# A retention layer with a ternary feed-forward network: weight tiles rounded and clipped in mid-slot, and a new order of the opening

## What was changed

- The clips of a tile now work in place in its staging buffer (`wmk` goes), and the state is scaled in place (`Sm` goes); a sixth `wst` buffer takes their room and `Eb[2]` no longer stages weights.
- Rounding on ScalarE: of the four tiles of a slot, three are rounded between the decay of the next chunk and the K unload (`round_mid`), one at the slot's end (`round_end`). The clips on VectorE: two in the middle, after the state is scaled (`clip_mid`), two at the end, on tiles rounded earlier (`clip_end`). The stores and reloads of SyncE move with them.
- The opening: all 8 tiles of Wk are loaded ahead of the third input; K is projected after the third input's transposes, by turns into `KO` and `AY`; the gates of pair 0 follow chunks 0 and 1; the first four Q/V projections stand ahead of the sixth input's transposes.
- Four of the eight tiles of Wo are centred and cast in the opening instead of slot 0.
- The first Q/V projection of a slot stands ahead of the next pair's gates.

```diff
@@ -102,10 +102,9 @@
...
     xnT = [sb1("xnT%d" % i, [128, 8 * PT], BF16) for i in range(3)]
-    wst = [sb1("wst%d" % i, [128, 1024], F32) for i in range(5)]
+    wst = [sb1("wst%d" % i, [128, 1024], F32) for i in range(6)]
     xin = [sb1("xin0", [128, D], F32), sb1("xin1", [128, D], F32)]
     ksq = sb1("ksq", [128, D], F32)
-    wmk = sb1("wmk", [128, 1024], BF16)
     wqo = [sb1("wqo%d" % i, [128, 1024], F8) for i in range(4)]
...
@@ -295,7 +293,15 @@
...
     sum_at = {c: list(range(5 * (c - 1), min(64, 5 * c))) for c in range(1, 14)}
-    quant_at = {c: list(range(4 * (c - 14), 4 * (c - 13))) for c in range(14, 30)}
+    Q0, Q1 = 14, 29
+    round_mid, round_end, clip_mid, clip_end = {}, {}, {}, {}
+    for c in range(Q0, Q1 + 1):
+        n = 4 * (c - Q0)
+        round_mid[c] = list(range(max(0, n - 1), n + 2))
+        round_end[c] = [n + 2] if c < Q1 else [n + 2, n + 3]
+        clip_mid[c] = list(range(max(0, n - 2), n))
+        clip_end[c] = [n, n + 1] if c < Q1 else list(range(n, n + 4))
...
@@ -313,7 +319,11 @@
...
-    stage = wst + [Eb[2]]
+    stage = wst
+    def k_bank(c):
+        return AY if c in (1, 3) else KO
...
@@ -378,40 +388,42 @@
...
-            q.dma_start(wst[k % 5][:], fw_src(k % 64)).then_inc(fw_in[k % 5], 16)
+            q.dma_start(wst[k % 6][:], fw_src(k % 64)).then_inc(fw_in[k % 6], 16)
...
                 q.wait_ge(fw_abs_s, n - n // 4)
-            load_fw(n + 5)
+            load_fw(n + 6)
...
             q.dma_start(fw_dst(n), wqo[n % 4][:]).then_inc(wqo_st[n % 4], 16)
-            if n + 5 < 64:
-                load_fw(64 + n + 5)
+            if n + 6 < 64:
+                load_fw(64 + n + 6)
...
         load_x(1)
-        load_w(0, 6)
+        load_w(0, 8)
         load_x(2)
-        load_w(6, 8)
+        load_w(8, 12)
         load_x(3)
-        load_w(8, 16)
+        load_w(12, 16)
         load_x(4)
-        load_w(16, 24)
+        load_w(16, 20)
         load_x(5)
+        load_w(20, 26)
         load_x(6)
...
         spread_e(0)
+        spread_e(1)
         spread_p(0)
-        spread_e(1)
         spread_p(1)
-        load_w(24, 32)
+        load_w(26, 32)
         load_x(7)
         load_x(8)
         def load_w2(j):
...
@@ -425,8 +437,6 @@
...
                 next_tile(n)
-            for n in quant_at.get(c - 1, []):
-                put_tile(n)
             if 1 <= c and c + 8 < NTT:
...
@@ -435,20 +445,23 @@
...
                 store_gates(c // 2 + 1)
+            if c + 2 < NTT:
+                spread_e(c + 2)
             if c == 0:
...
                 q.wait_ge(wcast_s, 20)
-            if c + 2 < NTT:
-                spread_e(c + 2)
-            if c == 0:
-                for k in range(5):
+                for k in range(6):
                     load_fw(k)
...
                             ).then_inc(x2_st[(c - 1) % 2], 16)
+            for n in clip_end.get(c - 1, []):
+                put_tile(n)
             if c + 2 < NTT:
                 spread_p(c + 2)
+            for n in clip_mid.get(c, []):
+                put_tile(n)
             if c == NTT - 2:
...
@@ -559,8 +572,8 @@
...
             e.wait_ge(t_free, xt_at(c))
-            if c:
-                e.wait_ge(kred_done, min(c, 4))
+            if c >= 2:
+                e.wait_ge(kred_done, c - 1 if c < 4 else 4)
             if c >= 5:
...
@@ -606,6 +619,8 @@
...
                     e.wait_ge(yfm_out, c)
+                else:
+                    e.wait_ge(kred_done, 4)
                 e.wait_ge(qv_out, 8 * (c // 2 + 1))
...
@@ -676,17 +691,24 @@
...
         e.wait_ge(const_in, 2 * 16)
-        for c in range(5):
+        for c in range(3):
             in_transposes(c)
...
         k_proj(1)
-        in_transposes(5)
+        in_transposes(3)
         tb += 1
...
         gates(0)
+        in_transposes(4)
+        tb += 1
         k_proj(3)
-        for pc in range(8):
+        for pc in range(4):
+            qv_proj(0, pc)
+            qn += 1
+        in_transposes(5)
+        tb += 1
+        for pc in range(4, 8):
             qv_proj(0, pc)
...
@@ -694,11 +716,12 @@
...
             scores(c, 0)
+            if p + 1 < NP:
+                qv_proj(p + 1, 4 * i)
+                qn += 1
             if i == 0 and p + 1 < NP:
...
             if p + 1 < NP:
-                qv_proj(p + 1, 4 * i)
-                qn += 1
                 qv_proj(p + 1, 4 * i + 1)
...
@@ -850,7 +873,7 @@
...
                                  AX.X, ALU.add))
-            L.done(e.tensor_reduce(ksm[:, lo:lo + 16], KO[:].rearrange("p (h j) -> p h j", j=DK),
+            L.done(e.tensor_reduce(ksm[:, lo:lo + 16], k_bank(c)[:].rearrange("p (h j) -> p h j", j=DK),
                                    AX.X, ALU.add), kred_done)
...
@@ -925,9 +948,10 @@
...
             e.wait_ge(p_in[c % 2], 32 * (c // 2 + 1))
+            e.wait_ge(sbf_done, c)
             L.settle()
             L.done(e.tensor_tensor(
-                Sm[:].rearrange("p (a j) -> p a j", j=DK), Sf[:].rearrange("p (a j) -> p a j", j=DK),
+                Sf[:].rearrange("p (a j) -> p a j", j=DK), Sf[:].rearrange("p (a j) -> p a j", j=DK),
                 row4(Pb[c % 2][:])[:, :, CH - 1:CH].broadcast_to([128, 8, DK]), ALU.mult), sm_done)
...
@@ -937,24 +961,23 @@
...
             else:
-                e.wait_ge(sbf_done, c)
                 L.settle()
-                L.done(e.tensor_tensor(Sf[:], Sm[:], DS[:], ALU.add), sf_done)
+                L.done(e.tensor_tensor(Sf[:], Sf[:], DS[:], ALU.add), sf_done)
         def sum_tile(n):
-            e.wait_ge(fw_in[n % 5], 16 * (n // 5 + 1))
-            L.done(e.tensor_reduce(absacc[:, n:n + 1], wst[n % 5][:], AX.X, ALU.add,
+            e.wait_ge(fw_in[n % 6], 16 * (n // 6 + 1))
+            L.done(e.tensor_reduce(absacc[:, n:n + 1], wst[n % 6][:], AX.X, ALU.add,
                                    apply_absolute_value=True), fw_abs_v)
...
             L.settle()
-            step(e.tensor_scalar(wmk[:], wst[k % 5][:], -BIGM, 1.0, ALU.add, ALU.min))
+            step(e.tensor_scalar(wst[k % 6][:], wst[k % 6][:], -BIGM, 1.0, ALU.add, ALU.min))
             if n >= 4:
...
             L.settle()
-            L.done(e.tensor_scalar(wqo[n % 4][:], wmk[:], -1.0, None, ALU.max, saturate=False), fw_q)
+            L.done(e.tensor_scalar(wqo[n % 4][:], wst[k % 6][:], -1.0, None, ALU.max, saturate=False), fw_q)
...
@@ -1055,30 +1078,54 @@
...
             step(e.tensor_copy(b2g[:, 32 + lo:48 + lo], glb[:, 48:64]))
-        casts = {1: (0, 4), 2: (4, 8), 3: (8, 16), 4: (16, 24)}
-        for c in range(5):
-            ln_in_a(c)
-            ln_in_b(c)
-            unload_xT(c)
-            for n in range(*casts.get(c, (0, 0)), 2):
-                cast_w(n)
+        ln_in_a(0)
+        ln_in_a(1)
+        ln_in_b(0)
+        ln_in_b(1)
+        cast_w(0)
+        unload_xT(0)
+        cast_w(2)
+        unload_xT(1)
+        cast_w(4)
+        cast_w(6)
+        ln_in_a(2)
+        cast_w(8)
+        ln_in_b(2)
+        cast_w(10)
+        unload_xT(2)
+        ln_in_a(3)
+        cast_w(12)
+        ln_in_b(3)
+        cast_w(14)
         k_reduce(0)
+        cast_w(16)
+        cast_w(18)
         k_reduce(1)
+        gate_max(0)
+        ln_in_a(4)
+        unload_xT(3)
+        gate_z(0)
+        ln_in_b(4)
+        gate_lr(0)
+        cast_w(20)
+        gate_om(0)
+        cast_w(22)
+        gate_bias(0)
+        k_reduce(2)
         ln_in_a(5)
+        unload_xT(4)
         ln_in_b(5)
-        gate_max(0)
-        gate_z(0)
-        gate_lr(0)
-        gate_om(0)
+        centre_w(24)
+        centre_w(25)
+        k_reduce(3)
+        gate_max(1)
         unload_xT(5)
-        k_reduce(2)
-        gate_bias(0)
-        k_reduce(3)
+        gate_z(1)
         ln_in_a(6)
+        gate_lr(1)
         ln_in_b(6)
-        gate_max(1)
-        gate_z(1)
-        gate_lr(1)
+        centre_w(26)
+        centre_w(27)
         for c in range(NTT + 1):
...
@@ -1109,8 +1156,10 @@
...
                 shrink_state(c)
+            for n in clip_mid.get(c, []):
+                quant_tile(n)
             if c == 0:
-                for n in range(24, 32):
+                for n in range(28, 32):
                     centre_w(n)
...
@@ -1126,11 +1175,9 @@
...
                 ln_in_b(c + 7)
-            for n in quant_at.get(c, [])[:1]:
-                quant_tile(n)
             if nextgate:
                 gate_lr(p + 2)
-            for n in quant_at.get(c, [])[1:]:
+            for n in clip_end.get(c, []):
                 quant_tile(n)
...
@@ -1271,43 +1318,48 @@
...
         e.wait_ge(vec_const, 1)
-        casts = {1: (1, 5), 2: (5, 9), 3: (9, 17), 4: (17, 25)}
-        for c in range(5):
-            ln_in_c(c)
-            for n in range(*casts.get(c, (0, 0)), 2):
-                cast_w(n)
+        ln_in_c(0)
+        ln_in_c(1)
+        for n in (1, 3, 5, 7):
+            cast_w(n)
+        ln_in_c(2)
+        cast_w(9)
+        cast_w(11)
+        ln_in_c(3)
+        cast_w(13)
```

(60 more changed lines are left out.)

## What the kernel has to compute

```python
# layer 0: attention-like recurrence, x is [16, 2048, 1024], H = 16 heads of 64
xn = layernorm(x)
q, k, v = proj(Wq), proj(Wk), proj(Wv)
k = k / max(norm(k), 1e-12)
k_bar = k.mean(axis=-1)
gamma = sigmoid(W_gamma * k_bar + b_gamma); lam = sigmoid(W_lambda * k_bar + b_lambda)
rho = (1 - lam) * gamma
S = rho_t * S + (1 - rho_t) * outer(v_t, k_t);  y_t = q_t @ S      # scan over t
x = x + layernorm(y @ Wo.T)
# feed-forward, 1024 -> 4096 -> 1024, both weights made ternary on the fly
h = layernorm(x, ln1_w, ln1_b)
h = act_quant(h) @ weight_quant(w1).T + b1
h = layernorm(gelu(h), ln2_w, ln2_b)
h = act_quant(h) @ weight_quant(w2).T + b2
x = x + layernorm(h)
# weight_quant(w): s = 1 / clip(mean(|w|), 1e-5); clip(round(w * s), -1, 1) / s
```

## The kernel as it stood

| what | before |
|---|---|
| time, median of 3 runs | 1978.34 us (1977.15 to 1985.39) |
| the profiled execution's own time | 1983.51 us |
| its span on the slowest core | 1981.8 us |
| spans of the 8 cores | 1963.1 to 1981.8 us |
| PE (matmul) busy | 1666.1 us, 84% |
| DVE (VectorE) busy | 1396.8 us, 70% |
| ACT (ScalarE) busy | 1030.1 us, 52% |
| granted TensorE clock, cores | 0.928 to 0.935 |
| `F` matmuls of the second feed-forward product | 464.6 us |
| K projection matmuls (line 573) | 150.5 us, 460 ns each |
| rounding, `s_wst` (line 1212) | 64 of 1.226 us |
| clip, `s_wmk` (line 953) | 64 of 0.694 us |
| clip to fp8, `s_wqo` (line 957) | 64 of about 0.69 us |

### Profiler output for the unedited kernel

One profiled execution on the slowest core, in us unless ns is written; L12 is line 12 of the kernel. 1 busy time (PEld: TensorE's weight loads), 2 busy tenths in 40 slices (PEclk: granted clock), 3 DMA queues, 4 the chain that ended last, 5 costly groups with the idle time before them and its releaser, 6 DMA issues.

```text
span 1981.8 us, 33501 instructions; the slowest of 8 cores (1963.1 to 1981.8 us)
## 1 busy us (share of the span) xinstructions
PE 1666.1 (84%) x11058; PEld 917.3 (46%) x11058; DVE 1396.8 (70%) x2250; ACT 1030.1 (52%) x1812; POOL 154.5 (8%) x201
## 2 busy tenths in 40 slices
PE   0469988986776777665699999999999999999997
PEld 0145655654444444442344454444445444444543
DVE  3357877877677676753587877778787777878774
ACT  2266777876565656651345444454544445454442
POOL 0001111111101011110000000000000000000000
PEclk9789999988888888877799999999999999999998
DMA  7357888885575565669201011010101101010100
GB/s 231 111 181 229 278 284 287 276 278 189 186 235 183 179 215 183 206 162 243 90 22 43 25 40 43 22 43 23 43 22 43 43 23 43 22 44 22 43 22 22
DMA packets 76345, 241.90 MB, mean 122 GB/s; under 512 B 8720, under 2 KB 26256, under 8 KB 71696
## 3 DMA queue, kind: packets, MB, share of 16 engines
q1 hardware_dynamic: 75456, 236.09, 36.5%
q0 software_dynamic: 720, 3.67, 1.4%
HBM read 200.93 MB, written 42.47 MB: 123 GB/s over the span
## 4 chain that ended last, share of the span: by engine, by line
PE 60%; DVE 15%; issue 7%; ACT 7%; DMA 6%; SPq 3%; POOL 1%; DVEq 1%; ACTq 0%; POOLq 0%
PE F L764 22%; PE F1a L746 11%; PE F1b L746 11%; PE KO L573 6%; DVE s_wmk L953 2%; DMA s_E<-lts 2%; DVE s_wqo L957 2%; PE TPb L728 2%; PE TPa L728 2%; SPq L462 2%; PE QBa L588 2%; ACT s_E L1250 2%; ACT s_wst L1212 1%; PE F1a L750 1%; PE F1b L750 1%
## 5 line engine op out<-in xcount | busy, mean ns | idle before, releaser
L764 PE MATMUL F<-s_w2r,s_qhfm 128*128 128x512 fp8e4 x2048 | 464.6, 380 | 0.5 <-ACT s_qhfm L1354 0.5
L764 PEld LDWEIGHTS F<-s_w2r,s_qhfm 128*128 128x128 bf16 x2048 | 195.5, 98 | 214.2 <-issue 3.5
L746 PE MATMUL F1a<-s_w1r,s_qxfm 128*128 128x512 fp8e4 x1024 | 245.5, 383 | 3.1 <-ACT s_qxfm L1354 3.1
L746 PE MATMUL F1b<-s_w1r,s_qxfm 128*128 128x512 fp8e4 x1024 | 241.9, 379 | 0.0
L1250 ACT ACTIVATE s_E<-s_E,s_ebias 128x128 f32<-128x128 f32 x512 | 156.0, 389 | 73.1 <-POOL s_E L502 73.0
L1364 ACT ACTIVATE s_gel<-F1a,s_c1col 128x1024 f16<-128x1024 f32 x64 | 71.0, 1110 | 198.2 <-PE F1a L750 198.2
L573 PE MATMUL KO<-s_wk,s_xnT 128*128 128x512 bf16 x512 | 150.5, 460 | 26.9 <-DVE s_xres L826 14.4
L746 PEld LDWEIGHTS F1a<-s_w1r,s_qxfm 128*128 128x128 bf16 x1024 | 100.8, 99 | 126.5 <-issue 8.1
L746 PEld LDWEIGHTS F1b<-s_w1r,s_qxfm 128*128 128x128 bf16 x1024 | 98.9, 98 | 113.5
L673 PE MATMUL KO<-s_wo,s_Yfm 128*128 128x512 bf16 x512 | 125.7, 402 | 26.3 <-DVE s_ksm L853 22.9
L961 DVE TENSOR_REDUCE s_sm<-s_gel 128x1 f32<-128x4096 f16 x32 | 141.4, 4420 | 3.8 <-DVE s_gel L1020 0.5
(11 more groups left out here) (172 smaller groups left out, 2755.9 us busy)
## 6 DMA issues: line engine op xcount, KB each, us to landing
s_E<-lts SPq DMA_DIRECT2D x32, 1024.0 KB, 7.9
s_wst<-w1T SPq DMA_DIRECT2D x64, 512.0 KB, 7.3
s_wst<-w2T SPq DMA_DIRECT2D x64, 512.0 KB, 6.4
s_xin<-x SPq DMA_DIRECT2D x32, 512.0 KB, 8.7
s_Pb<-pts SPq DMA_DIRECT2D x64, 256.0 KB, 7.9
s_xres<-x SPq DMA_DIRECT2D x32, 512.0 KB, 9.3
x2s<-s_xres SPq DMA_DIRECT2D x32, 512.0 KB, 8.4
s_xq<-x2s SPq DMA_DIRECT2D x32, 512.0 KB, 4.2
```

Source lines behind the costliest of these rows:

```text
L746: i = e.matmul(F1[n % 2][:, half * 512:(half + 1) * 512], qxfm[c % 2][:, kc * 128:(kc + 1) * 128], w1r[:, lo:lo + 512], start=(kc == 0), s ...
L764: i = e.matmul(F2[:, eh * 512:(eh + 1) * 512], qhfm[:, kc * 128:(kc + 1) * 128], w2r[:, kc * D + eh * 512:kc * D + (eh + 1) * 512], start= ...
```

## Timing with the edit

Change in run time: -4.0%.

The changed kernel is faster: the ratio to the kernel before is 0.9598, 95% interval 0.957 to 0.9626, which on 1980 us is a gain of 80 us (74 to 85). Its median over all 4 runs was 1925.68 us (1900.14 to 2034.78), against 1980.39 us (1977.15 to 1985.39) for the 4 runs of the kernel before. In two of the four runs one die of the chip ran at a lower clock and took 51 and 135 us longer, so the ratio rests on the two undisturbed runs, of 1900.14 and 1900.40 us.

What follows compares the result with a forecast made beforehand. The prediction took VectorE's order to set the pace in slots 14 to 29, and the feed-forward network to start when the slots end. Sum: 1978 - 45 (rounding) - 25 (opening) = 1908 us, called 1910, range 1882 to 1945.

Steps and rivals of the forecast that it cites:

- VectorE sets the pace of those slots, and its waits are the price: Slots 14 to 29: VectorE's order sets the pace; earlier rounding takes away nearly all its 67.7 us wait for ScalarE.
- The size of that term, 45 us: Slots 14 to 29: 3 us gained in odd slots, 4 in even ones, about 50 us, taken as 45.
- Three roundings ahead of the K unload: Slots 14 to 29: 3.7 us of ScalarE work, free in even slots, holding the unload up about 3 us in odd.
- The opening, 25 us: Before and in slot 0: K's weights first, two pairs of banks, four centrings of 1.23 us fewer; 25 us gained.
- First scores near 100 us: Opening: Q/V projections start near 66 us, about 30 us with the decay; weighted scores near 100 instead of 128.6 us.
- the longer queue of ScalarE: Opening: ScalarE's longer queue of casts eats some of the gain, which is taken as 25 us.
- The opening's gain moves the end one for one: Both changed stretches: the slots' end moves the start of the feed-forward network, which runs at full PE load behind them.
- The way to a slower kernel: ScalarE becomes pacemaker, 16 slots each lose 2 us more than VectorE gains, opening as before: about 2005 us; slower 0.05.

## Afterwards

### Why the prediction was right

The prediction said 1910 us in a range of 1882 to 1945; the undisturbed runs took 1900 us. The main cause of the gain is in the slots that round and clip the weights of the feed-forward network: with the new places of rounding and clips alone the kernel measured 0.9689 of the time before (0.9666 to 0.9712), 62 us of the 80. With the new opening alone it measured 0.9869 (0.9837 to 0.9901), 26 us.

- **VectorE sets the pace of those slots, and its waits are the price: right.** The prediction took the gain from VectorE's wait for ScalarE's rounding. From the output of chunk 14 to that of chunk 29 this wait fell from 65.0 to 6.5 us, and its wait for TensorE's transposes from 21.8 to 1.1 us; 20.9 us of new waits came in. VectorE's idle time fell by 59.0 us in all; with 6.0 us more of busy time in the same stretch, the stretch became 54.2 us shorter, and with the slot ahead of it 59.8.
- **The size of that term, 45 us: too small.** This is the term that was mis-sized; it measured 60 in the trace and 62 with the rounding and clips changed alone. The prediction reckoned 3 us for an odd slot and 4 for an even one, which is 56 us over 16 slots, rounded it to 50 and took another 5 off, with no row behind either cut. Nor did it count that the two clips in mid-slot also cover most of the delay of the K unload: with all four clips at the slot's end, the rounding still early, the kernel took 27 us more than the changed one; its wait for the transposes was 21.2 us again and that for the K unload 17.7 us instead of 7.3.
- **Three roundings ahead of the K unload are free in even slots and cost about 3 us in odd ones: right for the unload, too high for the slot.** In an odd slot the roundings held the unload up by 3.3 us. VectorE waited 1.11 us for it, against 0.25 us before, for it was clipping meanwhile; over the whole stretch this wait grew from 4.9 to 7.3 us, where 3 us in each of eight odd slots would be 24. A delay counts where it meets the engine that sets the pace.
- **The opening, 25 us: right in size,** with 26 us measured for it alone (20 to 32 by the interval). The reasons given for it were K's weights ahead of the third input, two pairs of banks, and four centrings fewer in slot 0. With the second pair of banks taken away the changed kernel was 3 us slower (4.8 us in the trace), and with all eight tiles of Wo centred and cast in slot 0 again 3 us faster, both within the measurement. So neither carries the 26 us by itself; both were not taken away together. What is left is the order: K projections start at 32.08 us instead of 55.91, while weights still arrive, and the DMA engines, once at 0.11 of their time between 75 and 100 us, work at 0.58. The order of loads and the order of projections were not tried apart, so how they share the gain stays open.
- **First scores near 100 us: right,** 99.29 us, but two numbers beside it were off. The prediction set this against 128.6 us before; the first scores of the kernel before were weighted at 125.65 us, so the lead is 26.4 us and not 28.6. And it gave about 30 us from the first Q/V projection (near 66 us; it started at 63.86 instead of 99.94) to the scores; that took 35.4 us, against 25.7 before. In it TensorE waits twice for ScalarE to unload Q and V, 4.74 and 5.30 us (once, 4.16 us, before), and 2.19 us of casts of Wo stand right ahead of the decay; with all of Wo in slot 0 again the scores came at 94.15 us. This is the longer queue of ScalarE for which the prediction took something off.
- **The opening's gain moves the end one for one: not quite.** In the trace the lead was 32.7 us after slot 0; the summing slots lost 5 and the last chunk 3.7, where VectorE waits 14.8 us for an input tile (12.3 before). Why the summing slots lose it was not tried. With the opening alone the lead was 30.5 us after slot 0 and the span 30.8 us shorter. That the 25 us taken came so near the measured 26 is in part luck: the rows gave 28.6 for the scores and 4.9 for the centrings, and what was taken off was an estimate without a row.
- **The way to a slower kernel,** ScalarE as the pacemaker with 2 us lost in each slot, did not come about: ScalarE's busy time in the rounding slots is 256 us of 421 before and 256 of 368 after, and VectorE's wait for the K unload behind the roundings grew by 2.4 us in all.
- **What the prediction didn't speak of:** the first Q/V projection now stands ahead of the gates, on which TensorE had waited 32.4 us in these slots before. With only this exchange undone it waits 7.2 us for them, so the earlier rounding had taken most of that wait away, and the kernel measured 0.9549 (0.9526 to 0.9573), no worse than the changed one's 0.9598 (0.957 to 0.9626). TensorE doesn't set the pace there, and this exchange bought nothing; whether it cost 2 us or 10 stays open.

### What to carry to other kernels

Where an engine works in program order and sets the pace, list its waits in the stretch and add them up: work of its own put into one wait costs nothing up to that wait's length, and may cover the next one too. Produce what it consumes half a stage earlier, and charge a delay on the producer only with what the pacing engine still feels of it. A gain worked out slot by slot from the rows should not be cut by feel; a wait of an engine that doesn't set the pace brings nothing by itself, as the gates' 32.4 us on TensorE show here.

### What the runs showed of the hardware

**A removed wait shifted TensorE's low clock to another product.** Two of the matmul groups in the stretch from 430 to 800 us (us busy, mean ns), first of the kernel before, then after. The stretch holds more slots of the kernel after, so only the means compare:

```profile
L573 PE MATMUL KO<-s_wk,s_xnT 128*128 128x512 bf16 x208 | 69.8, 510 | 8.2 <-DVE s_xres L826 8.2
L673 PE MATMUL KO<-s_wo,s_Yfm 128*128 128x512 bf16 x208 | 47.0, 379 | 0.0
```

```profile
L688 PE MATMUL KO<-s_wo,s_Yfm 128*128 128x512 bf16 x240 | 69.4, 454 | 29.0 <-DVE s_ksm L876 28.8 <-issue 0.2
L586 PE MATMUL KO<-s_wk,s_xnT 128*128 128x512 bf16 x208 | 61.2, 461 | 8.6 <-DVE s_xres L849 8.5
```

The K projection got quicker (510 to 461 ns) and the output projection slower (379 to 454 ns): TensorE now stands idle ahead of the latter, 28.8 us in all, for the K reduction behind the late K unload. With two roundings in mid-slot instead of three, and no clips there, this wait was 9.4 us and the mean stayed at 379 ns. The windows of one odd slot of the kernel after show it: K projection, the idle stretch, output projection.

```profile
633.80:637.40 3.60, 3.60 (x19) 1.71 (x20) 3.50 (x5) 3.51 (x12) 0.00 (x0) 1.00 0.89 313
...
642.95:646.95 4.00, 0.00 (x2) 0.03 (x2) 2.78 (x4) 3.95 (x7) 0.00 (x0) 0.86 0.97 259
646.95:653.40 6.45, 6.45 (x20) 2.46 (x21) 4.25 (x10) 2.40 (x5) 2.52 (x2) 0.56 0.53 196
```

Sixteen matmuls of 128x512 take 3.6 us at a granted clock of 1.00 (2.4 GHz) and 6.43 us at 0.56, so most of the time at the 1.2 GHz level, after 4.00 us of idleness. The Trainium skill, "TensorE: Matmul & The Clock Gate", Part 1: The HAM clock gate, says that an idle array falls back to 1.2 GHz and that activity releases it to 2.4 GHz. The trace agrees.

**Some VectorE operations lasted longer beside GpSimd.** An operation on 128x64 elements that takes 0.2 us took nine times that when GpSimd's mask of `s_E` ran (timeline of the kernel after):

```profile
649.63 0.23 DVE L896 TENSOR_TENSOR s_zg<-s_zg,s_b2g 128x64 f32<-128x64 f32 x1
649.71 2.01 POOL L515 TENSOR_SCALAR_AFFINE_SELECT s_E<-s_E 128x2048 f32<-128x2048 f32 x1
649.96 1.81 DVE L898 TENSOR_SCALAR s_zg<-s_zg 128x64 f32<-128x64 f32 x1
651.68 0.15 DVE L837 SCALAR_TENSOR_TENSOR s_smi<-s_mvi,s_smi 128x1 f32<-128x1 f32 x1
```

The median of line 898 is 195 ns; five of its 16 took 1.81 us, and two clips took 1.88 and 2.33 us instead of 0.69. Not every operation is held: the writes of `xres` (line 849) started while a mask ran in half of the rounding slots, one input of theirs in the PSUM tile `KO`, and none took longer than 1.29 us. In these slots VectorE sets the pace, so 1.2 to 1.8 us go at each such meeting: 8.9 us in five of them in the rounding slots before, 12.1 us in eight after. That GpSimd causes it is read from the overlap in time; no run took the mask away.

**DMA transfers got slower as the stage got shorter.** The median from issue to landing of the feed-forward weight tiles (64 loads of each of the two matrices, summing and rounding taken together) went from 7.3 and 6.4 us to 10.0 and 9.3 us. The same bytes pass in fewer microseconds: the DMA share from chunk 14 to 29 is 0.77 against 0.60. The sixth buffer is not the reason by itself: with it and the old places of the rounding the medians were 7.2 and 6.3 us, at a share of 0.60. VectorE's 5.0 us of waiting for the stores of clipped tiles may come of the same, but with the gates ahead again, at a share of 0.78, that wait was 1.1 us.
